# Sixteen MLP units moved among the input transposes, with twelve input buffers and another pacing of the table pieces

## The diff under test

Sixteen MLP units (pairs 0 and 1, ordered by block of tokens) run while the input tiles are transposed, each once its block's four tiles are there; the loop keeps 4 units a step. Twelve input tiles have buffers (four where the scan's buffers will be), and the first 8 MLP weight chunks stand ahead of the other weights in GpSimd's queue. The first K, V and R units and the mixes of block 0 come after the transposes. The table pieces follow the MLP units beyond the 16, nine pieces for four units. At the block changes a mix is split by one `gate` or `hidden`.

```diff
 NG = 32
 ND = 8
 NPA = 5
+NPRO = 16
...
     xin = [f32(A_WDA + i * 4096, 1024) for i in range(4)] + [f32(A_MIX + 8192 + i * 4096, 1024) for i in range(4)]
-    x_at = (0, 1, 2, 3, 4, 5, 6, 7, 0, 1, 2, 3, 6, 7, 0, 1)
+    xin += [f32(A_ZB + i * 4096, 1024) for i in range(4)]
+    x_at = tuple(range(12)) + (0, 1, 2, 3)
...
     order = []
-    for i in range(4 * NPAIR):
+    for i in (0, 4, 1, 5, 2, 6, 3, 7) + tuple(range(8, 4 * NPAIR)):
         order += [("mlp", i, 0), ("mlp", i, 1)]
         if NPA * 4 - 3 <= i < NPA * 4 + NB:
             k = i - (NPA * 4 - 3)
...
     def units(u):
-        return range(9 * u // 2, 9 * (u + 1) // 2)
+        return range(NPRO + 4 * u, NPRO + 4 * u + 4)
...
-        for t in range(8):
+        for t in range(12):
             load_x(t)
 
-        for t, n in ((0, 8), (1, 9), (2, 10), (3, 11), (6, 12), (7, 13), (8, 14), (9, 15)):
+        for t, n in ((0, 12), (1, 13), (2, 14), (3, 15)):
             e.wait_ge(dv_xnt, t + 1)
             load_x(n)
...
+        for c in range(8):
+            load_gu(c)
         for m in range(KC):
             e.dma_start(out=wk_m[m], in_=d_wk[m]).then_inc(ld_wk[m], 16)
             e.dma_start(out=wv_m[m], in_=d_wv[m]).then_inc(ld_wv[m], 16)
@@ -423,12 +427,10 @@
             e.dma_start(out=wr_m[m], in_=d_wr[m]).then_inc(ld_wr[m], 16)
         for m in range(4):
             e.dma_start(out=wq_m[m], in_=d_wq[m]).then_inc(ld_wq[m], 16)
-        for c in range(8):
-            load_gu(c)
         n = 0
         for pair in range(2, NPAIR):
             end = at["mlp", 4 * (pair - 2) + 3, 1] + 1
-            while n < 2 + 83 * end // 45:
+            while n < 2 + 9 * max(0, 8 * (pair - 1) - NPRO) // 4:
                 cast_tab(n)
                 n += 1
             e.wait_ge(pe_u, end)
...
             if what == "mlp":
                 pair, b = i // 4, i % 4
+                if n < NPRO:
+                    e.wait_ge(ac_xfm, 4 * b + 4)
                 for s, ps, done in ((0, ps_g, pe_g), (1, ps_u, pe_u)):
                     c = 4 * pair + 2 * j + s
                     e.wait_ge(ld_gu[c % 8], 16 * (c // 8 + 1))
...
         for t in range(NT):
             transposes(t)
-            if t == 13:
-                k_unit(0)
+            if t >= 5:
+                mlp_unit(t - 5)
+        for n in range(11, NPRO):
+            mlp_unit(n)
+        k_unit(0)
         v_unit(0)
         k_unit(1)
         r_unit(0)
...
         k = 0
         e.memset(c_eps[:], 1e-5).then_inc(dv_const, 1)
         e.memset(xn_all[:, :, 0:1], 0.0)
-        for i in range(2):
-            e.memset(zbuf[i][:, :, 0:1], 0.0)
...
-        def mix(i, b, done):
+        def mix(i, b, done, between=None):
             out = (mix_k, mix_v, mix_r)[i]
             for c in range(KC):
+                if c == 4 and between is not None:
+                    hidden(between)
                 e.wait_ge(ac_mix, KC * (3 * b + i) + c + 1)
                 mm = e.scalar_tensor_tensor(out=out[:, ts(c, TB)], in0=xn_all[:, c, b * TB:(b + 1) * TB],
                                             scalar=c_vec[:, 48 + 8 * i + c:49 + 8 * i + c], in1=out[:, ts(c, TB)],
...
@@ -875,12 +882,17 @@
                 stats(2 * p + 3)
             norm(2 * p)
             norm(2 * p + 1)
-            if p == 3:
-                mix(0, 0, dv_mixk)
-            if p == 5:
-                mix(1, 0, dv_mixv)
+            for n in (2 * p - 7, 2 * p - 6):
+                if n >= 0:
+                    hidden(n)
+        for i in range(2):
+            e.memset(zbuf[i][:, :, 0:1], 0.0)
+        for i, done in ((0, dv_mixk), (1, dv_mixv), (2, dv_mixr)):
+            hidden(9 + 2 * i)
+            hidden(10 + 2 * i)
+            mix(i, 0, done)
+        hidden(15)
         step_s(0)
-        mix(2, 0, dv_mixr)
         for u in range(NU):
             b, m = u // KC, u % KC
             t = 4 * b + m // 2
@@ -895,7 +907,8 @@
                 next(pairs)
             step_o(u)
             ns = units(u)
-            hidden(ns[0])
+            if not (b + 1 < NB and m in (6, 7)):
+                hidden(ns[0])
             if m % 2 == 0:
                 best_keys(t)
             if m == 7 and b + 1 < NB:
@@ -908,9 +921,9 @@
                 for _ in pairs:
                     pass
             if b + 1 < NB and m == 5:
-                mix(0, b + 1, dv_mixk)
+                mix(0, b + 1, dv_mixk, units(u + 1)[0])
             if b + 1 < NB and m == 6:
-                mix(1, b + 1, dv_mixv)
+                mix(1, b + 1, dv_mixv, units(u + 1)[0])
             if m == 7:
                 soft_a(b)
         soft_b(NB - 1)
@@ -1004,48 +1017,13 @@
                          in_=ps_t[t % 2].rearrange("p (c n) -> p c n", c=KC), func=AF.Copy).then_inc(ac_xfm, 1)
 
 
-        def mix(i, b):
+        def mix(i, b, between=None):
             out = (mix_k, mix_v, mix_r)[i]
             for c in range(KC):
+                if c == 4 and between is not None:
+                    gate(between)
                 e.activation(out=out[:, ts(c, TB)], in_=xn_all[:, c, 1 + b * TB:1 + (b + 1) * TB], func=AF.Copy,
                              scale=c_vec[:, 8 * i + c:8 * i + c + 1]).then_inc(ac_mix, 1)
-
-        rs(0)
-        for t in range(NT):
-            if t % 2 == 0 and t + 2 < NT:
-                rs(t // 2 + 1)
-            to_fm(t)
-            if t == 5:
-                e.wait_ge(ac_xfm, 4)
-                mix(0, 0)
-            elif t == 9:
-                e.wait_ge(dv_xnt, 6)
-                mix(1, 0)
-            elif t == 13:
-                e.wait_ge(dv_xnt, 14)
-                mix(2, 0)
...
+        rs(0)
+        for t in range(NT):
+            if t % 2 == 0 and t + 2 < NT:
+                rs(t // 2 + 1)
+            to_fm(t)
+            if t >= 6:
+                gate(t - 6)
+        e.wait_ge(dv_xnt, NT)
+        for i in range(3):
+            for n in ((10,), (11, 12), (13, 14))[i]:
+                gate(n)
+            mix(i, 0)
+        gate(15)
...
@@ -1114,14 +1128,15 @@
                 if n == ns[2] and m == 7 and b + 1 < NB:
                     e.wait_ge(pe_r, KC * (b + 1))
                     mix(2, b + 1)
-                gate(n)
+                if not (b + 1 < NB and m in (6, 7) and n == ns[0]):
+                    gate(n)
                 store_ya(n - 1)
             if b + 1 < NB and m == 5:
                 e.wait_ge(pe_k, KC * (b + 1))
-                mix(0, b + 1)
+                mix(0, b + 1, units(u + 1)[0])
             if b + 1 < NB and m == 6:
                 e.wait_ge(pe_v, KC * (b + 1))
-                mix(1, b + 1)
+                mix(1, b + 1, units(u + 1)[0])
             if u + 1 < NU:
                 receptance(u + 1)
         soft(NB - 1)
```

More of the change, by code:

```diff
@@ L214, in build @@
     ld_vec, ld_keys = sem("ld_vec"), sem("ld_keys")
-    ld_x = [sem("ld_x%d" % i) for i in range(8)]
+    ld_x = [sem("ld_x%d" % i) for i in range(12)]
     st_tab = [sem("st_tab%d" % i) for i in range(NTAB)]
@@ L1004, in to_fm @@
                          in_=ps_t[t % 2].rearrange("p (c n) -> p c n", c=KC), func=AF.Copy).then_inc(ac_xfm, 1)
-        def mix(i, b):
+        def mix(i, b, between=None):
             out = (mix_k, mix_v, mix_r)[i]
             for c in range(KC):
+                if c == 4 and between is not None:
+                    gate(between)
                 e.activation(out=out[:, ts(c, TB)], in_=xn_all[:, c, 1 + b * TB:1 + (b + 1) * TB], func=AF.Copy,
                              scale=c_vec[:, 8 * i + c:8 * i + c + 1]).then_inc(ac_mix, 1)
-        rs(0)
-        for t in range(NT):
-            if t % 2 == 0 and t + 2 < NT:
-                rs(t // 2 + 1)
-            to_fm(t)
-            if t == 5:
-                e.wait_ge(ac_xfm, 4)
-                mix(0, 0)
-            elif t == 9:
-                e.wait_ge(dv_xnt, 6)
-                mix(1, 0)
-            elif t == 13:
-                e.wait_ge(dv_xnt, 14)
-                mix(2, 0)
-        def exps(u):
-            b = u // KC
-            o3 = out3[:, ts(u % 2, 3)]
-            e.wait_ge(dv_S, u + 1)
-            if u >= 2:
-                e.wait_ge(dv_rwkv, u - 1)
-            e.activation(out=zbuf[u % 2][:, 0, 1:513], in_=ps_k, func=AF.Exp, bias=o3[:, 0:1])
-            mm = e.activation(out=z2[u % 2], in_=ps_k, func=AF.Exp, bias=o3[:, 1:2])
-            if b:
-                mm = e.activation(out=efac[:, u % 2:u % 2 + 1], in_=o3[:, 2:3], func=AF.Exp)
-            mm.then_inc(ac_z, 1)
-        def inverse(u):
-            e.wait_ge(dv_den, u + 1)
-            e.activation(out=den[u % 2], in_=den[u % 2], func=AF.Ln).then_inc(ac_lnd, 1)
-            e.wait_ge(ac_lnd, u + 1)
-            e.activation(out=den[u % 2], in_=den[u % 2], func=AF.Exp, scale=-1.0).then_inc(ac_rden, 1)
-        def soft(b):
-            e.wait_ge(dv_smax, b + 1)
-            e.activation(out=probs[:, ts(b, 128)], in_=probs[:, ts(b, 128)], func=AF.Exp).then_inc(ac_texp, 1)
         def gate(n):
@@ L1069, in gate, with exps, inverse, soft @@
```

(21 more changed lines are left out.)

## The program it belongs to

```python
xn = _layernorm(x)                                     # x: (8, 2048, 1024) float32
# recurrent part (RWKV)
xx = jnp.pad(xn, ((0, 0), (1, 0), (0, 0)))[:, :-1]
xk = xn * time_mix_k + xx * (1.0 - time_mix_k)         # xv and xr alike
k = jnp.einsum('btc,dc->btd', xk, Wk)                  # v alike
sr = jax.nn.sigmoid(jnp.einsum('btc,dc->btd', xr, Wr))
s = jnp.einsum('btd,cd->btc', sr * _wkv(w, time_first, k, v), Wo)   # w = -exp(time_decay), a scan over t
# experts: each token picks 4 x 8 of 16384 by product keys (queries xn @ Wq.T)
w_e = _silu(jnp.einsum('btd,bthkd->bthk', xn, down_embed[indices])) * softmax(scores)
experts = jnp.einsum('bthk,bthkd->btd', w_e, up_embed[indices])
# MLP with 4096 hidden channels
mlp = _silu(xn @ Wg.T) * (xn @ Wu.T) @ Wd.T
out = x + s * _silu(mlp + experts)
```

## The kernel as it stood

| what | value |
|---|---|
| time, median of 3 (lowest to highest) | 1824.37 us (1822.23 to 1829.24) |
| profiled execution: its own time, span of the core shown | 1824.57 us, 1823.0 us |
| spans of the 8 cores | 1808.0 to 1823.0 us |
| TensorE matmul busy, share of the span | 1336.9 us, 73% |
| VectorE / ScalarE / GpSimd busy | 1232.6 / 810.9 / 797.1 us |
| chain that ended last: TensorE, DMA, VectorE, issue | 35%, 32%, 13%, 12% |
| table piece, from issue to landing, median | 15.0 us (down), 15.3 us (up) |

### One profiled run, no edit

The page is one execution under the profiler, slowest core; times in us unless marked ns, Lnnn a source line. Parts: engine busy times, 40 slices in busy tenths (PEclk is TensorE's granted clock), DMA queues, the critical chain, the costliest instruction groups (busy, mean ns, idle before and its releaser), DMA issues.

```text
span 1823.0 us, 23410 instructions; the slowest of 8 cores (1808.0 to 1823.0 us)
## 1 busy us (share of the span) xinstructions
PE 1336.9 (73%) x5536; PEld 517.6 (28%) x5536; DVE 1232.6 (68%) x2843; ACT 810.9 (44%) x1618; POOL 797.1 (44%) x908
## 2 busy tenths in 40 slices
PE   1599979998899889997433666677666766666656
PEld 1344434443344334443000112122121322212211
DVE  6656775666766775666444777677777777767776
ACT  3534454444544553444322444444444444444444
POOL 3222221212222222122644666666676656667664
PEclk9999999999999999999555787887888988889998
DMA  9999999999999999999999999999999999999998
GB/s 229 176 104 124 129 125 127 146 123 143 125 107 124 122 117 138 120 121 165 253 267 267 316 321 325 311 320 317 311 330 324 327 324 324 320 324 325 311 322 280
DMA packets 152453, 413.93 MB, mean 227 GB/s; under 512 B 16384, under 2 KB 24576, under 8 KB 152320
## 3 DMA queue, kind: packets, MB, share of 16 engines
q0 software_dynamic: 129760, 370.47, 92.1%
q1 hardware_dynamic: 9504, 29.63, 4.7%
q10 hardware_dynamic: 13056, 12.34, 2.4%
HBM read 497.57 MB, written 83.89 MB: 319 GB/s over the span
## 4 chain that ended last, share of the span: by engine, by line
PE 35%; DMA 32%; DVE 13%; issue 12%; ACT 5%; POOL 2%; DVEq 1%; ACTq 0%; POOLq 0%
DMA arena<-tabb,expi 31%; PE ps_b L494 10%; PE ps_c L494 8%; PE ps_a L494 4%; PE ps_d L494 3%; PE ps_b L571 2%; PE ps_c L571 2%; DVE arena L963 2%; ACT arena L1151 2%; PE ps_d L649 1%; POOL arena L474 1%; PE ps_a L649 1%; DMA arena<-wgS 1%; DVE arena L745 1%; PE ps_b L649 1%
## 5 line engine op out<-in xcount | busy, mean ns | idle before, releaser
L474 POOL DMA_INDIRECT arena<-tabb,expi x512 | 590.0, 1152 | 360.6 <-PE ps_a L649 106.8
L963 DVE SCALAR_TENSOR_TENSOR arena<-arena 128x1024 bf16<-128x1024 bf16 x256 | 313.7, 1225 | 169.6 <-DMA arena<-tabb,expi 168.8
L1151 ACT ACTIVATE arena<-arena 128x1024 bf16<-128x1024 bf16 x256 | 270.8, 1058 | 312.0 <-DVE arena L970 312.0
L494 PE MATMUL ps_b<-arena 128*128 128x512 bf16 x1024 | 250.8, 388 | 42.9 <-DVE arena L867 37.2
L649 PE MATMUL ps_a<-arena 128*128 128x512 bf16 x384 | 143.4, 466 | 151.4 <-DVE arena L924 150.7
L494 PE MATMUL ps_c<-arena 128*128 128x512 bf16 x1024 | 244.0, 381 | 0.0
L970 DVE TENSOR_TENSOR arena<-arena 128x1024 bf16<-128x1024 bf16 x256 | 176.5, 689 | 95.0 <-DMA arena<-tabb,expi 93.4
L649 PE MATMUL ps_d<-arena 128*128 128x512 bf16 x320 | 120.9, 471 | 126.5 <-DVE arena L924 125.5
L867 DVE TENSOR_TENSOR arena<-arena,ps_c 128x512 bf16<-128x512 bf16 x128 | 85.9, 683 | 186.6 <-PE ps_c L494 154.6
L1156 ACT ACTIVATE wfin<-dots 128x1 f32<-128x1 f32 x512 | 101.0, 204 | 226.1 <-DVE arena L963 201.0
L413 POOL DMA_DIRECT2D tabb<-upE x128 | 66.3, 518 | 290.5 <-DMA tabb<-upE 278.5
(11 more groups left out here) (120 smaller groups left out, 1681.6 us busy)
## 6 DMA issues: line engine op xcount, KB each, us to landing
tabb<-downE POOLq DMA_DIRECT2D x128, 256.0 KB, 15.0
tabb<-upE POOLq DMA_DIRECT2D x128, 256.0 KB, 15.3
arena<-x_nat SPq DMA_DIRECT2D x32, 512.0 KB, 10.0
arena<-wgS POOLq DMA_DIRECT2D x32, 256.0 KB, 15.6
arena<-wuS POOLq DMA_DIRECT2D x32, 256.0 KB, 16.8
arena<-wdT POOLq DMA_DIRECT2D x32, 256.0 KB, 19.1
arena<-tabb,expi POOLq DMA_INDIRECT x512, 10.6
out_nat<-arena SPq DMA_DIRECT2D x15, 512.0 KB, 8.6
```

Of the source, the lines that this page charges most:

```text
L474: e.indirect_dma_start(out=gslot[n % NSLOT], out_offset=None, in_=d_tabb, in_offset=IndirectOffsetOnAxis(ap=expi[:, n:n + 1], axis=0)).the ...
L494: mm = e.matmul(out, w[:, ts(kc)], rhs(kc), start=(kc == 0), stop=(kc == KC - 1))
L963: e.scalar_tensor_tensor(out=gslot[slot][:, 0:1024], in0=gslot[slot][:, 0:1024], scalar=1.0, in1=xnl, op0=ALU.mult, op1=ALU.mult, accum_ou ...
L1151: e.activation(out=pdot[q % 2], in_=pdot[q % 2], func=AF.Copy, accum_out=dots[:, g:g + 1]).then_inc(ac_dots, 1)
```

## Measured

Change in run time: +2.9%.

| | before | changed |
|---|---|---|
| median (lowest to highest), 4 runs each | 1826.80 us (1822.23 to 1865.11) | 1894.78 us (1870.92 to 1926.71) |
| ratio, 95% interval | | 1.0292 (1.0182 to 1.0401) |
| profiled execution: its own time, span of core 1 | 1824.57 us, 1823.0 us | 1903.50 us, 1862.0 us |
| first gather, core 1 | 848.16 us | 900.80 us |
| last MLP matmuls of TensorE begin, core 1 | 854.41 us | 845.67 us |

The change is slower by 2.9% (1.8 to 4.0%).

What follows compares the result with a forecast made beforehand. Up to the first gather the table pieces on GpSimd's DMA queue were taken to bound the kernel, not TensorE. A gather 9 us earlier and a lost 7 us wait sum to 16 us: 1808 us, range 1786 to 1829.

Steps and rivals of the forecast that it cites:

- the 47 transfers: End of GpSimd's queue before the first gather: 38 pieces, four loads, five pieces in flight, ending near 839 us.
- the 47 us: Total wait of GpSimd's weight loads for TensorE before the change, set against 523 us waiting for pieces to land.
- The 2.15 us: Time taken for each transfer left in GpSimd's queue after the last weight loads go out at about 738 us.
- the 9 us: First gather: the table would be complete near 839 us, 9 us before the earlier kernel's 848 us.
- the table, not TensorE, sets the start of the second stage: First gather: TensorE's stage would end about 45 us earlier, but the table pieces would not follow.
- that wait of 7 us: After the first gather: a gather's 7 us wait for the first table matmul would be lost.
- what the moved units free on TensorE: First stage: 16 units, 54 us, go into idle time; loop begins 9 us later, TensorE's stage ends 45 us earlier.
- The rival that was named: Transfers saturated at 2.4 us each, late start never made up: first gather near 860 us, about 1830 us; slower given 0.08.
- the 16 us: Whole kernel: the predicted total gain, of 54 us moved.

## Afterwards

### Why the prediction was wrong

**Main cause.** The change is 2.9% slower because its new formula for the table pieces, the 256 copies that must all have landed before the first gather, counts only MLP units. The 16 down-projection units in the middle of the stage hand out nothing, so GpSimd's DMA queue idles there (DMA share 0.19 and 0.41 in stretches of 52 and 18 us that had 1.05 and 1.07 before, together 53 us), and the table, and with it the first gather, comes 52.6 us late on core 1 (900.8 instead of 848.2 us). Two runs show that it is the pacing: with the down units counted again and the units still moved, the time was 1.0047 of the kernel before; with such a pacing put into the kernel before, and no unit moved, it was 1.0266. Two more show that it is the idle stretch and not the number of pieces left for the end, 38 in the changed kernel and 18 before. With 18 left and the down units not counted, the queue still idled 32 us and the first gather came 31 us late; with 18 left and the down units counted, the DMA share from 320 to 372 us was 1.04 and the first gather came 45 to 60 us before the changed kernel's on most cores of the same chip.

**The step that failed: the last weight loads go out at about 738 us, and the 47 transfers then left in the queue end near 839 us, 9 us before the first gather of the kernel before.** It took for granted that the queue stays full from the first piece to the last, and looked at the new formula only by its two ends, the pieces held back at the start and the 38 left behind the last loads. In between the formula hands out 18 pieces a pair where the old one handed out 22, 29 and 22 in the three pairs that hold the down units. A row of the kernel before showed the danger, read the other way: the prediction set the 47 us that GpSimd's weight loads waited for TensorE against 523 us of waiting for pieces, as a sign that the queue is never starved, but that described the old pacing, whose `end` counted the down units. After the change that wait was 114 us, with one of 51.5 us in which no piece went out. The last weight loads went out at 788 us: TensorE had done the units that they wait for at about 767 us, as it was 9 and not 45 us ahead, and then the loads still stood behind pieces. The 47 transfers took 112 us, 2.4 us each. The 2.15 us that the prediction took for each is near the end of the stage in the kernel before (27 transfers in 59 us, 2.2 us each), but no row of the prediction shows it; with the 2.4 us that it has for the whole stage the same sum ends at 851 us, so the 9 us hung on that term.

**Right: the table, not TensorE, sets the start of the second stage.** TensorE ended its first stage 9 us sooner and then stood still for 62 us. Right too was that the early gathers would no longer wait for the first table matmul: that wait of 7 us is gone (the longest on core 1 is now 1.5 us), and the way from the first gather to this matmul took 8.3 instead of 16.4 us. And outside the idle stretch the queue is saturated. Over the part of the stage that is paced, the DMA engines moved 124 GB/s both in the kernel before (100 to 848 us) and in the changed kernel with the down units counted (110 to 830 us): no higher rate was there to make up an idle stretch. A run with a higher rate per MLP unit, and only 18 pieces left for the end, showed the same: its queue idled 32 instead of 53 us, its gather came 21.5 us sooner than the changed kernel's, and the rest of the loss stayed (1.0106 of before). The Trainium skill ("DMA: Bandwidth & Descriptors", "Measured (HBM→SBUF, 128 partitions, SWDGE, issued from GpSimd)") gives about 358 GB/s for each core when both cores of a memory domain stream. An estimate from the rows of the kernel before comes to some 321 GB/s of memory traffic in that stretch: GpSimd's queue landed 83 MB in 748 us, read as float32, so 166 MB, with 1 MB of other loads; 65 MB of it (247 pieces) and 8 MB of ScalarE's stores were written to DRAM, 240 MB in all. The profile of the whole execution counts 319 GB/s read and written over the span. Both are near the 358 GB/s and below it, but no run here separates the memory from other limits.

**Wrong in size: what the moved units free on TensorE.** The prediction let 54 us of units go into 58 us of idle time, with the loop 9 us later, and TensorE done 45 us sooner. Half of that idle time lies before 34 us, when the first block's tiles aren't there yet and no unit can run. From then on TensorE was full: the 16 moved units with the transposes between them ran until 99 us, and the first MLP unit of the loop began at 113 instead of 81 us, 32 us later. So 22 us could be left; the end came 8.7 us sooner. The rest went in the loop: from its first MLP unit to the last TensorE was busy 672 instead of 720 us, 48 us less and not 54, at a mean granted clock of 0.97 instead of 0.99, and it stood idle 62 instead of 55 us.

**The rival that was named, a late start of the pieces at 2.4 us each and a time of 1830 us, was not what happened.** The 2.4 us came true, but the late start cost little. The DMA share between 75 and 92 us was 1.07, between 92 and 107 us 0.77: about 3.5 us idle, against 53 us in the middle.

**The other edge.** With the down units counted at nine pieces for four units the last piece went out at 829.7 us, 63 us before the changed kernel's, but the time was still 1.0047 of before: the pieces stood ahead of the weights, TensorE waited 27.6 us for weights, and the first gather waited 30 us for TensorE's last R unit. Pieces and weights share one queue; the Trainium skill ("DMA: Bandwidth & Descriptors", "Two DMAs through the same engine are not ordered") says that descriptors of one queue start in order, and the traces agree: on core 1 of the changed kernel gate weights issued at 371 us, when the queue had run empty, landed 7.1 us after their issue, and those issued at 788 us behind pieces 17.3 us after it. At 59 pieces for 28 units, down units counted, the wait for weights was 7.1 us and the time 0.9908 (0.9873 to 0.9942) of before. That is some 17 us, the size of the 16 us that the prediction gave to the change, but not shown to be the same gain: 9 of those 16 us were a first gather at 839 us, and it came at 843 to 864 us there. How these 17 us came about stays open.

### What to carry to other kernels

A background copy that is handed out by counting foreground work must count all work that takes time; list what the formula hands out in each stretch, not only its first and last value, and set it against the time of that stretch. Where the queue is full everywhere else, idle time of it comes back as a later end: here 53, 60 and 32 us of idle queue went with a first gather 53, 65 and 31 us later. And idle time of an engine can be filled only from the moment when the inputs of the moved work are there: read the idle time after that moment, not that of the whole stretch.

### What was not expected of the hardware

One transfer behind the last weights took 2.4 us in the changed kernel (47 in 112 us) and 2.2 us in the kernel before (27 in 59 us: 18 pieces, four loads and five pieces in flight); why isn't shown. And in one kernel on one core, weight loads of one size landed 7.1 us after their issue into an empty queue and 17.3 us after it behind pieces.
